# One core, a vision tower with routed experts: token rows kept in a ring of ten buffers and routed four images at a time

## The chip, the cores and the metric

The program runs on one core of a Trainium2 chip. The metric is the device time of one execution in microseconds (us). The engines are TensorE (PE in the rows; PEld is its loading of weights), VectorE (DVE), ScalarE (ACT), GpSimd (POOL) and SyncE (SP), which mostly issues DMAs.

## What is computed

64 images of 3 x 224 x 224 go through one block: patches are embedded, a layer norm with gain and offset, causal attention with twelve heads on the normalised tokens, and a mixture of experts on the normalised sum. Everything is float32. Cut to what matters here:

```python
h = tok(x)                                    # 197 tokens an image, 192 wide, layer norm
h = h + attention(layernorm(h))
h = h + ffn(layernorm(h)).reshape(...)

def ffn(h):                                   # all N = 64 * 197 tokens in one list
    pc = softmax(h @ Wsc + bsc)               # 4 common experts
    route_c, pmax_c = argmax(pc), max(pc)
    dropped = rank of a token among those of its expert, by pmax_c, >= N / 4
    common = expert[route_c](h) * pmax_c / pmax_c
    pu = softmax(h @ Wsu + bsu)               # 4 unique experts
    unique = expert_u[argmax(pu)](h) * max(pu) / max(pu)
    return common + dropped * unique
```

## The kernel before

The program has three stages, one behind the other: `attention` (embedding, attention, second norm, router), `common` (the common experts, 53 tiles of 256 rows sorted by expert) and `unique`. The change is in `attention` alone.

There an image is 200 rows (197 tokens and padding), held as 100 partitions x 2. Work is a software pipeline of 71 steps (`run_steps`, IMAGES + LAST): in step n each engine runs a list written out by hand (`step` in its block), in which `i(k)` is image n - k. Nothing is reordered: an engine that waits holds all that is behind it in its list. Image j is embedded in step j, its queries are made in step j+2, scores follow until j+6, its row set is made in j+6 (`residual`, `norm3_rows`), its router logits in j+7 (`router`, `add_router_bias`).

- A step begins on ScalarE with `n1_hi`, `exps`, `norm1_rows` and `patches_hi` (L815, the split of the patches into two parts); VectorE makes the low part in `patches_lo` (L972).
- The first norm: `sum_rows` and `stats1` on VectorE, at the end of its list; `root(i(1), 0)` (L1288, L1290), first in GpSimd's list; `norm1_rows` on ScalarE; `affine` (L1299, L1302) on GpSimd; `stats2`.
- At the head of the next step VectorE makes `s_n1t_lo` (L1041), for which TensorE's query matmuls (`qk`, L174) wait.
- GpSimd's other work: the sums of the rotary products (L1313), masks (`causal`, L1323), roots of the second and third norm, and the low part of a chunk of expert weights (`chunk_lo_part`, L1333). 56 chunks are split on the way, one a step from step 7, through two buffers `w_raw` and two `w_part`, and stored in `w_parts`.

The way of a token row to its place by expert: `residual` and `norm3_rows` fill one of two `packed` buffers (normalised row and residual, with columns for two scales and a number between). SP stores it to DRAM (`expert_in`, `store_rows`). Images are routed in batches, `BATCHES`, of eight at first and 4, 2, 2 at the end. At the end of a batch VectorE runs `batch_logits`, a step later `batch_softmax` (in the middle of its list) and `batch_argmax` (at its end), a step later `batch_places` (at its end): some thirty small instructions on all tiles of the batch, chained by `link` where one needs the one before. They give each row its place in the sorted list (`plan["pos_c"]`). The scales and numbers go to DRAM apart (`store_meta`). Four steps behind the batch, one image a step (`turn_of`), SP loads an image's rows back into one of three `stage` buffers (`load_stage`), and GpSimd scatters them to `sorted_rows` with two indirect DMAs, one a tile (`sort_rows`, L1353), at the end of its list. Behind the last step the rest of the images follow, then four tails of empty rows behind the ends of the experts' lists (L553, once `ends_ready` is set), and the tables of `common`.

## Time and profile before

| | |
|---|---|
| three runs | 2280.63 us median (2276.98 to 2286.22) |
| profiled execution | 2288.61 us, its span 2286.9 |
| busy: PE, DVE, ACT, POOL | 80%, 67%, 43%, 53% of the span |
| bytes moved by DMA | 331.82 MB, 145 GB/s in the mean |
| `attention` | to about 1475 us of the span |

The page counts busy time of each engine over the whole span, which holds three stages. A timeline gives an instruction's start and length in us from the span's start, its line, its tile names (buffer numbers left out), shapes, and in brackets the idle time of its engine before it with the one that released it. A median of runs and a profiled execution are two measurements; durations below are all of the one profiled execution.

### The profile page before, as it was taken

To read this page: it belongs to the slowest core of one execution; us is meant where nothing else is said; L and a number is where in the kernel's file an instruction comes from. 1 tells how busy PE (TensorE), PEld (TensorE's weight loads), DVE (VectorE), ACT (ScalarE), POOL (GpSimd) and SP (SyncE) were. 2 spreads that over 40 slices of the span, in tenths; PEclk is the share of its full clock that TensorE was granted. 3 is DMA by queue.
4 is the path that set the end of the run, shared out by engine and by line. 5 is a ranking of instruction groups with operands and counts; after the bars stand their busy time and mean duration, and the time that the engine had idled before them with its cause. 6 is when DMAs were issued, how large, how long until landed. Compare 5 with 4: busy or idle time off the path is not lost. (4 is left out here: it accounts for less than half of the span.)

```text
span 2286.9 us, 54320 instructions
## 1 busy us (share of the span) xinstructions
PE 1828.2 (80%) x18557; PEld 1643.3 (72%) x18557; DVE 1532.7 (67%) x3836; ACT 977.1 (43%) x2042; POOL 1215.3 (53%) x1593
## 2 busy tenths in 40 slices
PE   2799989989889889889898885056799889893886
PEld 2688868777777777777777764055798878883876
DVE  3578877777777777777777764265678556662564
ACT  2356656656556556556555542011232223231222
POOL 3456656767757767666667634201123656622553
PEclk9799989989989989989999975568899999996998
DMA  2446555656656656666666543531122542414542
GB/s 89 116 140 177 167 150 174 202 166 198 206 153 201 202 159 202 188 181 189 183 189 203 157 120 104 175 108 39 47 72 79 169 161 73 166 54 161 129 106 49
DMA packets 175345, 331.82 MB, mean 145 GB/s; under 512 B 53105, under 2 KB 120666, under 8 KB 175092
## 3 DMA queue, kind: packets, MB, share of 16 engines
q1 hardware_dynamic: 132372, 247.84, 37.0%
q0 software_dynamic: 25696, 40.79, 6.6%
q10 hardware_dynamic: 17024, 39.96, 5.1%
q8 instruction: 143, 2.34, 0.4%
q14 instruction: 110, 0.90, 0.1%
HBM read 374.57 MB, written 124.64 MB: 218 GB/s over the span
## 5 line engine op out<-in xcount | busy, mean ns | idle before, releaser
L1077 DVE TENSOR_REDUCE s_row_max<-psum 100x4 f32<-100x800 f32 (+2 forms) x320 | 282.7, 900 | 71.5 <-PE psum L653 70.1
L1561 POOL DMA_INDIRECT out_rows<-s_c_y,s_c_idx_out x106 | 104.3, 984 | 355.6 <-DVE s_c_y L1771 335.5
L897 ACT ACTIVATE s_p_k<-psum 100x800 f32<-100x800 f32 (+2 forms) x320 | 240.7, 777 | 83.6 <-PE psum L681 83.6
L1323 POOL TENSOR_SCALAR_AFFINE_SELECT s_p_k<-s_p_k 100x400 f32<-100x400 f32 (+2 forms) x320 | 193.9, 616 | 141.7 <-ACT s_p_k L897 141.6
L174 PE MATMUL psum<-s_w_hi,s_n1t_hi 128*100 128x384 f32 (+1 forms) x512 | 170.0, 332 | 104.1 <-DVE s_n1t_lo L1041 93.3
L174 PE MATMUL psum<-s_wemb_hi,s_x_hi 128*100 128x192 f32 x768 | 209.9, 273 | 37.5 <-DVE s_x_lo L972 34.4
L1288 POOL TENSOR_TENSOR s_rstd<-s_var_eps,s_minus_half 100x2 f32<-100x2 f32 x192 | 135.5, 706 | 188.9 <-DVE s_var_eps L1022 187.8
L1712 ACT CAST s_c_xt<-psum 128x512 fp32r<-128x512 f32 x53 | 31.1, 586 | 414.1 <-issue 274.6
L175 PE MATMUL psum<-s_wemb_lo,s_x_hi 128*100 128x192 f32 x768 | 204.2, 266 | 0.0
L176 PE MATMUL psum<-s_wemb_hi,s_x_lo 128*100 128x192 f32 x768 | 203.7, 265 | 0.0
L174 PE MATMUL psum<-s_c_w,s_c_act_hi 128*128 128x192 f32 x636 | 178.6, 281 | 21.2 <-DVE s_c_y L1771 21.2
L174 PEld LDWEIGHTS psum<-s_w_hi,s_n1t_hi 128*100 128x100 f32 x512 | 89.4, 175 | 124.8 <-DVE s_n1t_lo L1041 102.7
L175 PE MATMUL psum<-s_c_w,s_c_act_hi 128*128 128x192 f32 x636 | 176.3, 277 | 0.0
L176 PE MATMUL psum<-s_c_w,s_c_act_lo 128*128 128x192 f32 x636 | 176.0, 277 | 0.0
L174 PEld LDWEIGHTS psum<-s_wemb_hi,s_x_hi 128*100 128x100 f32 x768 | 137.7, 179 | 45.3 <-issue 32.2
L1313 POOL TENSOR_TENSOR s_qk_rot<-s_roped 100x192 f32<-100x192 f32 x256 | 162.6, 663 | 10.2 <-DVE s_roped L1053 10.2
L175 PE MATMUL psum<-s_w_lo,s_n1t_hi 128*100 128x384 f32 (+1 forms) x512 | 159.4, 311 | 0.0
L1353 POOL DMA_INDIRECT sorted_rows<-s_stage,s_pos_common x128 | 132.0, 1031 | 51.3 <-issue 33.1
L176 PE MATMUL psum<-s_w_hi,s_n1t_lo 128*100 128x384 f32 (+1 forms) x512 | 159.1, 311 | 0.0
L1053 DVE TENSOR_TENSOR s_roped<-psum,s_turns 100x768 f32<-100x768 f32 x128 | 122.5, 957 | 42.9 <-PE psum L176 38.3
L1723 ACT ACTIVATE s_c_act<-psum,s_c_b 128x256 f32<-128x256 f32 x318 | 124.2, 487 | 63.1 <-PE psum L1617 49.5
L174 PEld LDWEIGHTS psum<-s_c_w,s_c_act_hi 128*128 128x128 f32 x636 | 124.0, 195 | 27.0 <-DVE s_c_y L1771 27.0
(259 smaller groups left out, 6316.3 us busy)
## 6 DMA issues: line engine op xcount, KB each, us to landing
s_c_w<-w_parts ACTq DMA_DIRECT2D x53, 1536.0 KB
s_c_w<-w_parts ACTq DMA_DIRECT2D x53, 1152.0 KB
s_x_in<-in_x SPq DMA_DIRECT2D x64, 600.0 KB, 7.9
s_u_w<-w_parts ACTq DMA_DIRECT2D x19, 1536.0 KB
s_q_stack<-qk_dram SPq DMA_DIRECT2D x384, 75.0 KB
s_k_stack<-qk_dram SPq DMA_DIRECT2D x384, 75.0 KB
s_c_rows<-sorted_rows SPq DMA_DIRECT2D x53, 452.0 KB, 3.4
expert_in<-s_packed SPq DMA_DIRECT2D x64, 353.1 KB
```

The lines of the kernel that those rows point to most:

```text
L174: eng.matmul(out, a_hi, b_hi, start=first, stop=False)
L175: eng.matmul(out, a_hi, b_lo, start=False, stop=False)
L176: return eng.matmul(out, a_lo, b_hi, start=False, stop=last)
L897: ins = act.activation(dst.rearrange("p (s a) q -> p a s q", a=2), t_banks[:, :, at0:at0 + (b - a) * n].rearrange("p a (s q) -> p a s q", ...
L1053: dve.tensor_tensor(roped[t][:].rearrange("p a (x n) -> p a x n", n=CH), src.unsqueeze(1).to_broadcast([T, 2, parts, CH]), turns_sb[:, t]. ...
L1077: ins = dve.tensor_reduce(rmax[at.u % 2][:, t, 0:HEADS].rearrange("p (a s) -> p a s", a=2)[:, :, a:b], s_banks[:, :, at0:at0 + (b - a) * n ...
L1288: pool.tensor_tensor(rstd[n][:], var_eps[n][:], half[:], ALU.pow).then_inc(root_done[n], 1)
L1313: ins = pool.tensor_tensor(dst[:, :, a], r[:, 0, :, a], r[:, 1, :, 1 - a], ALU.add)
L1323: ins = pool.affine_select(out=d, in_=d, compare_op=ALU.is_ge, fill=0.0, base=0, pattern=[[0, 2 * (b - a)], [1, T]], channel_multiplier=-1)
L1353: pool.indirect_dma_start(sorted_rows, bass.IndirectOffsetOnAxis(ap=plan["pos_c"][:, g:g + 1], axis=0), stage[j % STAGES][:, t, :], None, ...
L1561: pool.indirect_dma_start(out, bass.IndirectOffsetOnAxis(ap=idx_out[n % 2][:, i:i + 1], axis=0), y[n % 2][:, i, :], None, bounds_check=NRO ...
L1723: ins = act.activation(act_f[n % 2][:, f, :], l1_bank[k][:, i, :], ACT.Gelu, bias=b1b[n % 2][:, f:f + 1])
```

## The change

Rows stay on chip until their places are known. `packed` is a ring of ten buffers (`HELD`) instead of two; VectorE and GpSimd write scales and numbers into it, GpSimd scatters out of it, and SP stores a row set once, complete, two steps before its scatter's step. `store_meta`, `load_stage` and the `stage` buffers are gone. `x_in`, `w_raw` and `w_part` are one buffer each instead of two, `xn` is gone (the first norm works in `h_new`), and `tail` lies on the embedding's weights and is set at the end.

Batches are of four images. Their routing is cut into eight pieces, of which a step runs two, at two places of VectorE's list: before `row_max(i(3), 0)` and before `sum_rows(i(0), 1)` (`pieces`). The instructions are those of the three old functions: piece 0 is the softmax's sums, reciprocal and product; 1 its maxima, reciprocal and the scales (`s_meta` before, now into the ring); 2 the first three of the argmax; 3 its fourth and the two masks (`s_mask`, `s_hot_u`); 4 the keys; 5 the scans, the carry and the offsets; 6 the three on `s_ahead`; 7 the places. The last three batches go faster (`FAST`). GpSimd's two scatters of a step stand apart, behind the roots of the second and the third norm; image j is scattered in step j + 15 (the last ones sooner). `batch_exp` moves to the end of ScalarE's list; on SP `store_chunk`, `load_chunk` and `load_x` head the list.

```diff
-BATCHES = [(8 * b, 8) for b in range(7)] + [(56, 4), (60, 2), (62, 2)]
+BATCHES = [(4 * b, 4) for b in range(15)] + [(60, 2), (62, 2)]
 GROUPS = 2 * max(c for _, c in BATCHES)
-STAGES = 3
+HELD = 10
+FAST_FROM = 59
...
-        x_in = [buf(f"x_in{i}", [128, KIN, ROWS]) for i in range(2)]
+        x_in = buf("x_in", [128, KIN, ROWS])
...
-        xn = buf("xn", [T, 2, C])
...
-        packed = [buf(f"packed{i}", [T, 2, ROW]) for i in range(2)]
+        held = buf("packed", [T, HELD, 2, ROW])
+        packed = [held[:, i] for i in range(HELD)]
...
-        tail = buf("tail", [128, 2, ROW])
-        stage = [buf(f"stage{i}", [T, 2, ROW]) for i in range(STAGES)]
-        w_raw = [buf(f"w_raw{i}", [128, WC]) for i in range(2)]
-        w_part = [buf(f"w_part{i}", [128, 2, WC], F32R) for i in range(2)]
+        tail = wemb[0][:].rearrange("p k c -> p (k c)")[:, 0:2 * ROW].bitcast(F32).rearrange("p (n c) -> p n c", n=2)
+        w_raw, w_part = buf("w_raw", [128, WC]), buf("w_part", [128, 2, WC], F32R)
...
+        def ready_step(b):
+            return sum(BATCHES[b]) - 1 + LAST + (2 if fast(b) else 4)
+
         turn_of = []
         for j in range(IMAGES):
             before = turn_of[j - 1] if j else 0
-            earliest = sum(BATCHES[batch_of(j)]) - 1 + LAST + 4
-            turn_of.append(max(earliest, before + (1 if before < IMAGES else j % 2)))
+            turn_of.append(max(ready_step(batch_of(j)) + 1, before + (1 if before < IMAGES else j % 2)))
+
+        def prefix_step(b):
+            return sum(BATCHES[b]) - 1 + LAST + (2 if fast(b) else 3)
...
-                    wait(sp, xlo_done, at, 1, -1)
-                    sp.dma_start(x_in[at.u % 2][:], x[at.n:at.n + 1].rearrange("b p k t -> (b p) k t"))\
-                        .then_inc(x_loaded[at.u % 2], 16)
+                    wait(sp, xlo_done, at, 1, 0)
+                    sp.dma_start(x_in[:], x[at.n:at.n + 1].rearrange("b p k t -> (b p) k t")).then_inc(x_loaded, 16)
...
-                def store_rows(at):
-                    if at is None:
-                        return
-                    wait(sp, n2_done, at, 1, 1)
+                def store_rows(j):
+
+                    b = batch_of(j)
+                    sp.wait_ge(scaled, b + 1)
+                    sp.wait_ge(ids_set, j + 1)
+                    sp.wait_ge(n2_done, j + 1)
                     rows = expert_in.rearrange("(b t p) c -> b p t c", b=IMAGES, t=2)
-                    sp.dma_start(rows[at.n:at.n + 1].rearrange("b p t c -> (b p) t c"), packed[at.u % 2][:])\
-                        .then_inc(rows_stored[at.u % 2], 16)
...
-                def load_stage(j):
...
+                    sp.dma_start(rows[j:j + 1].rearrange("b p t c -> (b p) t c"), packed[j % HELD])\
+                        .then_inc(rows_stored[j % HELD], 16)
...
-                    sp.wait_ge(chunk_lo, c + 1)
...
+                        sp.wait_ge(chunk_lo, c)
+                    sp.dma_start(w_raw[:], w_experts[c:c + 1].rearrange("q p n -> (q p) n")).then_inc(chunk_in, 16)
...
-                    sp.wait_ge(chunk_lo, c + 3)
+                    sp.wait_ge(chunk_lo, c + 1)
...
                 def step(s):
                     i = s.image
-                    store_rows(i(7))
+                    store_chunk(Step(s.n - 1))
+                    load_chunk(s)
                     load_x(i(-1))
-                    load_chunk(s)
                     store_qk(i(2))
                     place_max(i(4))
                     load_stacks(i(2))
-                    store_chunk(s)
                     for j in range(IMAGES):
-                        if turn_of[j] == s.n + 1:
-                            load_stage(j)
-                    store_meta(ending(s.n - LAST - 2))
-                sp.wait_ge(plan_set, 2)
-                sp.dma_start(sorted_rows[NULL_AT:NULL_AT + TS].rearrange("(p n) c -> p n c", n=2), tail[:])\
+                        if turn_of[j] == s.n + 2:
+                            store_rows(j)
+                run_steps(step)
+                for j in range(IMAGES):
...
-                    prefix(ending(at.n - 2))
+                    for b in range(len(BATCHES)):
+                        if prefix_step(b) == at.n + LAST:
+                            prefix(b)
...
-                    wait(act, h_done, at, 1, 0)
-                    normalised(at, 0, xs, xn, norm1)
+                    wait(act, bn[2], at, 1, -5)
+                    normalised(at, 0, xs, h_new[at.h], norm1)
...
-                    act.wait_ge(chunk_in[p], (c - p) * 8 + 16)
-                    act.wait_ge(chunk_out[p], (c - p) * 8 + 16)
-                    act.copy(w_part[p][:, 0, :], w_raw[p][:]).then_inc(chunk_hi, 1)
+                    act.wait_ge(chunk_in, 16 * c + 16)
+                    if c > 0:
+                        act.wait_ge(chunk_out, 16 * c)
+                    act.copy(w_part[:, 0, :], w_raw[:]).then_inc(chunk_hi, 1)
...
-                    batch_exp(ending(s.n - LAST - 1))
...
                     chunk_hi_part(s)
                     norm3_rows(i(6))
+                    batch_exp(ending(s.n - LAST))
...
-                    wait_dma(dve, rows_stored, at, 16, back=2)
-                    dve.tensor_tensor(h1[at.u % 2], m_rows, h_new[at.h][:], ALU.add).then_inc(m_read, 1)
+                    if at.n >= HELD:
+                        k = (at.n - HELD) // HELD + 1
+                        dve.wait_ge(rows_stored[at.n % HELD], 16 * k)
+                        dve.wait_ge(sorted_in[at.n % HELD], 32 * k)
+                    dve.tensor_tensor(h1[at.n % HELD], m_rows, h_new[at.h][:], ALU.add).then_inc(m_read, 1)
...
+                def batch_piece(b, piece):
...
+                    if piece == 1:
+                        link(dve.tensor_reduce(each(pmax, n), by_set(prob, n), AX.X, ALU.max))
+                        link(dve.reciprocal(each(total, n), each(pmax, n)))
+                        for at, k, c in runs_of(b):
+                            ins = dve.tensor_tensor(held[:, at:at + c, :, META:META + SETS],
+                                                    pmax[:, 2 * k:2 * (k + c), :].rearrange("p (b t) s -> p b t s", t=2),
+                                                    total[:, 2 * k:2 * (k + c), :].rearrange("p (b t) s -> p b t s", t=2),
+                                                    ALU.mult)
+                        ins.then_inc(scaled, 1)
+                    if piece == 2:
...
+                    if piece == 3:
+                        link(dve.tensor_tensor(by_set(wgt, n), by_set(wgt, n), over(top, n), ALU.is_equal))
...
+                    if piece == 4:
...
+                    if piece == 5:
...
+                    if piece == 6:
...
+                    if piece == 7:
...
+                SLOW = {(1, 0): (0,), (1, 1): (1,), (2, 0): (2,), (2, 1): (3,), (3, 0): (5,), (3, 1): (6,), (4, 0): (7,),
+                        (4, 1): (4,)}
+                FAST = {(1, 0): (0, 1, 2), (1, 1): (3, 4), (2, 1): (5, 6, 7)}
+
+                def pieces(n, slot):
+
+                    for b in range(len(BATCHES)):
+                        after = n - (sum(BATCHES[b]) - 1 + LAST)
+                        for piece in (FAST if fast(b) else SLOW).get((after, slot), ()):
+                            batch_piece(b, piece)
 
                 def step(s):
                     i = s.image
...
-                    batch_softmax(ending(s.n - LAST - 1))
                     stats2(i(1))
...
                     sum_rows(i(0), 0)
+                    pieces(s.n, 0)
+                    batch_logits(ending(s.n - LAST))
                     row_max(i(3), 0)
+                    pieces(s.n, 1)
                     sum_rows(i(0), 1)
                     stats1(i(0))
-                    batch_logits(ending(s.n - LAST))
-                    batch_argmax(ending(s.n - LAST - 1))
-                    batch_places(ending(s.n - LAST - 2))
...
-                    pool.tensor_tensor(xn[:], xn[:], g, ALU.mult).then_inc(gamma_done, 1)
+                    h = h_new[at.h][:]
+                    pool.tensor_tensor(h, h, g, ALU.mult).then_inc(gamma_done, 1)
                     wait(pool, gamma_done, at, 1, 1)
-                    wait(pool, bn[2], at, 1, -5)
-                    pool.tensor_tensor(h_new[at.h][:], xn[:], b, ALU.add).then_inc(h_done, 1)
+                    pool.tensor_tensor(h, h, b, ALU.add).then_inc(h_done, 1)
...
+                def number_rows(at):
+
+                    if at is None:
+                        return
+                    wait(pool, n2_done, at, 1, 1)
+                    pool.tensor_scalar(packed[at.n % HELD][:, :, META + 2], numbers[:], float(2 * at.n * T), None, ALU.add)\
                         .then_inc(ids_set, 1)
...
+                def sort_rows(j, t):
+
+                    if t == 0:
+                        pool.wait_ge(pos_ready, batch_of(j) + 1)
+                        pool.wait_ge(ids_set, j + 1)
+                    g = 2 * j + t
+                    pool.indirect_dma_start(sorted_rows, bass.IndirectOffsetOnAxis(ap=plan["pos_c"][:, g:g + 1], axis=0),
+                                            packed[j % HELD][:, t, :], None, bounds_check=LIST - 1,
+                                            oob_is_err=False).then_inc(sorted_in[j % HELD], 16)
...
                     causal(i(5), 0)
                     root(i(1), 1, n1_done)
+                    sort_turn(s.n, 0)
                     causal(i(5), 1)
+                    number_rows(i(7))
                     root(i(6), 2, n2_done)
+                    sort_turn(s.n, 1)
                     chunk_lo_part(s)
                     causal(i(5), 2)
-                    number_rows(ending(s.n - LAST))
-                    for j in range(IMAGES):
-                        if turn_of[j] == s.n:
-                            sort_rows(j)
```

## Rows read from the trace of the kernel before

**Rows 1.** Page, part 2: TensorE's busy tenths in 40 slices of the span.

```profile
PE   2799989989889889889898885056799889893886
```

**Rows 2.** Timeline of ScalarE: split of the patches; start us, us, line, out<-in, shapes.

```profile
198.93 1.18 ACT L815 CAST s_x_hi<-s_x_in 128x1200 fp32r<-128x1200 f32 x1
...
289.85 1.18 ACT L815 CAST s_x_hi<-s_x_in 128x1200 fp32r<-128x1200 f32 x1
...
378.52 1.18 ACT L815 CAST s_x_hi<-s_x_in 128x1200 fp32r<-128x1200 f32 x1
...
436.07 1.18 ACT L815 CAST s_x_hi<-s_x_in 128x1200 fp32r<-128x1200 f32 x1
...
1284.78 1.18 ACT L815 CAST s_x_hi<-s_x_in 128x1200 fp32r<-128x1200 f32 x1
```

**Rows 3.** Timeline of TensorE, a clean step; in brackets idle time before, and releaser.

```profile
251.93 0.42 PE L174 MATMUL psum<-s_w_hi,s_n1t_hi 128*100 128x384 f32 x1 [0.90 <-DVE s_n1t_lo L1041]
```

**Rows 4.** Busy time by stretch: PE, PEld, DVE, ACT, POOL, then PEclk, DMA.

```profile
200.00:290.00 90.00, 85.00 (x1054) 74.06 (x1044) 75.51 (x181) 60.23 (x122) 61.45 (x91) 1.00 0.62 174
436.00:532.00 96.00, 82.64 (x930) 71.22 (x922) 72.38 (x184) 52.81 (x106) 64.78 (x89) 0.91 0.62 178
```

**Rows 5.** Timeline of GpSimd and VectorE around the scatters of one step.

```profile
451.29 1.12 POOL L1353 DMA_INDIRECT sorted_rows<-s_stage,s_pos_common  x1 [0.33 <-DVE s_var_eps L1022]
...
453.74 0.73 POOL L1288 TENSOR_TENSOR s_rstd<-s_var_eps,s_minus_half 100x2 f32<-100x2 f32 x1
...
456.95 1.41 DVE L972 TENSOR_TENSOR s_x_lo<-s_x_in,s_x_hi 128x1200 fp32r<-128x1200 f32 x1 [1.46 <-ACT s_x_hi L815]
```

**Rows 6.** Timeline of GpSimd in a clean step.

```profile
244.84 0.85 POOL L1323 TENSOR_SCALAR_AFFINE_SELECT s_p_k<-s_p_k 100x200 f32<-100x200 f32 x2 [1.38 <-ACT s_p_k L897]
246.95 0.69 POOL L1288 TENSOR_TENSOR s_rstd<-s_var_eps,s_minus_half 100x2 f32<-100x2 f32 x1 [1.26 <-DVE s_var_eps L1022]
...
249.36 1.00 POOL L1333 TENSOR_TENSOR s_w_part<-s_w_raw,s_w_part 128x384 fp32r<-128x384 f32 x1 [1.45 <-ACT s_w_part L919]
...
251.55 0.69 POOL L1288 TENSOR_TENSOR s_rstd<-s_var_eps,s_minus_half 100x2 f32<-100x2 f32 x1 [0.70 <-DVE s_var_eps L1022]
```

**Rows 7.** Timeline of VectorE in the same clean step.

```profile
247.82 1.20 DVE L1077 TENSOR_REDUCE s_row_max<-psum 100x10 f32<-100x1000 f32 x1 [0.76 <-PE psum L653]
249.84 0.36 DVE L1009 TENSOR_TENSOR s_xs<-psum,s_tok_table 100x192 f32<-100x192 f32 x1 [0.82 <-PE psum L176]
```

**Rows 8.** Timeline of VectorE and GpSimd: the batch of four, images 56 to 59.

```profile
1368.05 0.25 DVE L1160 RECIPROCAL s_total<-s_total 100x16 f32<-100x16 f32 x1
...
1368.72 1.09 POOL L1323 TENSOR_SCALAR_AFFINE_SELECT s_p_k<-s_p_k 100x1000 f32<-100x1000 f32 x1 [4.33 <-ACT s_p_k L897]
...
1369.14 0.69 DVE L1166 TENSOR_TENSOR s_meta<-s_pmax,s_total 100x16 f32<-100x16 f32 x1
...
1378.38 0.55 POOL L1323 TENSOR_SCALAR_AFFINE_SELECT s_p_k<-s_p_k 100x400 f32<-100x400 f32 x1
1378.40 0.57 DVE L1186 TENSOR_TENSOR s_hot_u<-s_wgt,s_valid 100x32 f32<-100x32 f32 x1
```

**Rows 9.** The line of the scatters: duration ns min/median/max, first and last start.

```profile
L1353 POOL DMA_INDIRECT sorted_rows<-s_stage,s_pos_common x128: 988/997/1270, 373.9 to 1458.7; - x128
```

**Rows 10.** The tile x_in: its loads, us from issue to landing.

```profile
DMA to landing us min/median/max: 3.3/7.9/9.8
```

**Rows 11.** Timeline of ScalarE and GpSimd, one step behind the last image's start.

```profile
1380.09 0.81 ACT L897 ACTIVATE s_p_k<-psum 100x800 f32<-100x800 f32 x1
...
1384.10 0.57 POOL L1323 TENSOR_SCALAR_AFFINE_SELECT s_p_k<-s_p_k 100x400 f32<-100x400 f32 x1
```

**Rows 12.** Timeline of VectorE and GpSimd at the end of the stage.

```profile
1436.15 0.14 DVE L1437 TENSOR_SCALAR s_tables<-s_few_rows 1x1 int32<-1x1 int32 x1
...
1458.67 0.99 POOL L1353 DMA_INDIRECT sorted_rows<-s_stage,s_pos_common  x1 [0.30 <-issue]
1474.93 0.44 POOL L1580 MEMSET s_c_empty<- 128x410 uint32 x1 [15.27 <-POOLq L1388]
```

More of the change, by code:

```diff
@@ L219, in attention @@
         used = []
-        sorted_in = [sem(f"sorted_in{i}") for i in range(STAGES)]
+        sorted_in = [sem(f"sorted_in{i}") for i in range(HELD)]
         def sem(name):
@@ L284, in attention @@
         top, total, pmax = (buf(n, [T, GROUPS, SETS]) for n in ("top", "total", "pmax"))
[L285 to L286 removed]
+        numbers, number_i = buf("numbers", [T, 2]), buf("number_i", [T, 2], I32)
         order = buf("order", [T, EXPERTS])
@@ L316, in attention @@
         minus_set, ones_in, ms, pad_set = sem("minus_set"), sem("ones_in"), sem("set_once"), sem("pad_set")
-        x_loaded = [sem(f"x_loaded{i}") for i in range(2)]
+        x_loaded = sem("x_loaded")
         xhi_done, xlo_done, emb_split = sem("xhi_done"), sem("xlo_done"), sem("emb_split")
@@ L351, in attention @@
         scaled, mask_ready, prefix_done, pos_ready = sem("scaled"), sem("mask_ready"), sem("prefix_done"), sem("pos_ready")
-        meta_stored = [sem("meta_stored0"), sem("meta_stored1")]
-        ends_ready, tails_in = sem("ends_ready"), sem("tails_in")
-        staged = [sem(f"staged{i}") for i in range(STAGES)]
+        ends_ready, tails_in, tail_set = sem("ends_ready"), sem("tails_in"), sem("tail_set")
         m_read, o_read = sem("m_read"), sem("o_read")
@@ L411, in _ @@
                 sp.dma_start(identity[:], ident).then_inc(const_loaded, 16)
-                for i in range(2):
-                    sp.dma_start(w_raw[i][0:1, 0:1], ident[0:1, 0:1]).then_inc(chunk_out[i], 16)
                 sp.dma_start(table[:], tok_rows).then_inc(const_loaded, 16)
@@ new lines, in batch_piece @@
+                    a = ahead[:, 0:n, :]
+                    if piece == 0:
+                        dve.wait_ge(exp_out, b + 1)
+                        link(dve.tensor_reduce(each(total, n), by_set(prob, n), AX.X, ALU.add))
+                        link(dve.reciprocal(each(total, n), each(total, n)))
+                        link(dve.tensor_tensor(by_set(prob, n), by_set(prob, n), over(total, n), ALU.mult))
+                    if piece == 1:
[7 more added lines that the diff above has]
+                        ins.then_inc(scaled, 1)
@@ L1358, in step, with sort_turn @@
+                def sort_turn(n, t):
+                    for j in range(IMAGES):
+                        if turn_of[j] == n:
+                            sort_rows(j, t)
                 def step(s):
```

237 lines of the change are left out of this document (90 added, 147 removed).

## The prediction

> **What bounds the kernel now.** I read the page first: TensorE is busy for eight or nine tenths of nearly every slice up to slice 24, at about 1370 us, and falls to nothing in slice 26 [rows 1]. The change touches only the stage before that fall (64 images in 71 steps), so I then read the timeline of ScalarE at the split of the patches, which happens once a step: its starts give each step's length [rows 2]. Three kinds of step come out. From 198.93 to 289.85 five steps take 90.92 us, 18.18 each: everything is in them but the routing of a batch and the scatters. From 378.52 to 436.07 three steps take 57.55 us, 19.18 each: these have two scatters each. And from 289.85 to 1284.78 the 48 steps take 994.93 us, 20.73 each: the steps in which VectorE routes eight images make up the difference.
>
> The clean step is TensorE's. It idles once in it, 0.90 us, until VectorE's `s_n1t_lo` [rows 3]. VectorE reaches that instruction only after `sum_rows(i(0), 1)` and `stats1`, which wait for the last embedding matmul; so whatever makes `sum_rows(i(0), 1)` late lengthens the step one for one. The granted clock is 1.00 (2.4 GHz) in a stretch of clean steps, 0.91 in the mean where a batch is routed [rows 4].
>
> **Scatters.** In a step with scatters GpSimd does both at its end, each about 1.0 us with some 0.3 us before it; they hold it from 450.96 to 453.7, so that the root of the first norm, which in a clean step starts after 0.70 us of idling [rows 6], starts at 453.74. Behind it are queued `norm1_rows` and `patches_hi` on ScalarE, so VectorE idles 1.46 us before `s_x_lo` [rows 5]. That is the 1.00 us between 18.18 and 19.18. The change puts the first behind the second norm's root and the other behind the third's. There GpSimd idles in a clean step: 1.38 us until the next mask, 1.26 until the next root, 1.45 until the low part of the weights [rows 6]. One scatter with its issue is 1.3 to 1.45 us, so each fills its gap to within 0.1; `number_rows`, two elements a row, lies between nothing and the 0.55 us of a mask of 400 [rows 8]; it goes into the 1.26. I take the scatters at nothing, gain 1.00 us a step; if the gaps are taken by something else, up to that 1.00 comes back. `causal(5, 1)` and the low part are queued behind the moved scatters; they feed the next step's TensorE work, some 8 us later. The waits in front of the scatters are met a step earlier (`pos_ready`) or by the note of the same step (`ids_set`). No load to `stage` is waited for any more, and 353 KB a step need not be moved.
>
> **Routing.** A batch of eight put its argmax and its places between `stats1` and `s_n1t_lo`, exposed in full. Now a batch of four is eight pieces, two a step: slot 0 ahead of `row_max(i(3), 0)`, slot 1 ahead of `sum_rows(i(0), 1)`. VectorE idles there 0.76 and 0.82 us in a clean step [rows 7]. The pieces' lengths come from the one batch of four of the trace (56 to 59), with 0.03 us between chained instructions [rows 8]: reciprocals 0.25, four scans 0.66, and the reductions and products of 1367.8 to 1379.4, 12 in all, 0.17 to 0.26 but for the two below. So, by step of the cycle of four (pieces by number):
> - step A: piece 7 and the logits, 0.4 + 0.45, of which 0.1 overlaps; piece 4, 0.47. Both covered.
> - step B: piece 0, 0.76; piece 1, 0.75. Covered, if nothing holds them up.
> - step C: piece 2, 0.80; piece 3, 0.65. Covered likewise.
> - step D: piece 5, 1.05; piece 6, 0.70. 0.13 over in slot 0, nearly 0 in slot 1. TensorE's two prefix matmuls fall here too, exposed; each is at most the 0.42 us of one over 384 columns [rows 3], and they overlap: 0 to 0.84, I take 0.25.
> ScalarE's `batch_exp` (64 elements; the exponential over 800 takes 0.81 [rows 11]) now stands ahead of `n1_hi`, whose result `s_n1t_lo` needs: 0 to 0.4, I take 0.15, in step A.
>
> But something does hold them up. VectorE's product into `s_meta` took 0.69 us, where the reciprocal before it on as many elements took 0.25: it began at 1369.14 inside GpSimd's mask of 1368.72 to 1369.81 and ended just after it. `s_hot_u`, 0.57 for half as many elements as a 0.23 product, ended likewise with the mask of 1378.38 [rows 8]. In slot 1, which opens at 249.02, GpSimd runs the low part of a chunk, 249.36 to 250.36 [rows 6], in all steps with a chunk (7 to 62). So an elementwise product that begins after 249.36 waits till 250.36, then perhaps for the next mask (0.54). In B the product of piece 1 comes at 249.48: 0.5 us late at `sum_rows`. In C the second product of piece 3 comes at about 249.35: even chance, 0.4. In D the second and third products of piece 6 lie in it: 1.2. In A piece 4 ends its first product before it: 0. Sum of a cycle: A 0.15, B 0.5, C 0.4, D 1.2 + 0.25 = 2.5 us, 0.62 a step. **A step of 18.18 + 0.62 = 18.80 us.** The bounds of this term: 0.15 a step if no product meets the low part (A 0.15, D 0.4), 1.2 a step if each slot 1 is held to the end of low part and mask.
>
> **The rule on descriptors.** All 128 scatters took 0.99 to 1.27 us on GpSimd [rows 9], those beside VectorE's routing of eight among them, so I leave them at that. The Trainium skill, page "SBUF — State Buffer", section "SBUF: two separate sides", says that GpSimd cannot write the descriptors of its DMAs while VectorE runs an fp32 SBUF-to-SBUF operation of the kind that takes the shared port pair; the second scatter, now beside the pieces, would then be stretched. No scatter of this trace shows it; it is the fourth rival below.
>
> **Single buffers.** `x_in` is now one buffer: SP's `load_x` waits for `patches_lo` of the same step, and store_qk, place_max and the stack loads are queued behind it on SP. Split and `patches_lo` are 1.18 + 1.41 [rows 2, 5], with up to 0.5 between them for the rope products, 3.1; the issue is 0.45 and the load lands in 7.9 us, at most 9.8 [rows 10]: 11.5 to 13.4 us after the start of one split, with the next 18.2 after it. Cover 4.8 us at worst; cost nothing. What is queued behind it on SP waits for `qk_hi` and `qk_lo`, which VectorE reaches after `patches_lo`. `w_raw` and `w_part` are single too; their store and load now stand at the head of SP's step, ahead of `load_x`, where the load stood behind it before. The store of a row set waits for notes made 2 steps before, and the ring's slot (residual of image j+10, step j+16) for a scatter of step j+15, issued some 15 us ahead: nothing. At the start GpSimd clears ten row sets instead of two, eight times about 1 us (as its 384-wide operation [rows 6]), while the first loads run; 0, or 8 at most.
>
> **After the last image.** From 1284.78 on, three things go: the rest of the last batch of eight (argmax and places; such a batch costs (994.93 - 48 x 19.18)/6 = 12.4 us in all, nearly all of it in steps that follow); 1.8 us of the softmax of batch 56 to 59 ahead of `s_rden` (1368.05 to 1369.83) [rows 8]; and masks that wait behind the scatters. The mask of 1384.10 started 3.2 us after the exponentials' end with four scatters ahead of it [rows 11]; one more did so, two had half as many ahead. 12 + 1.8 + 3.2 + 3.0 + 1.5 is 21; the small pieces and pairs of scatters give 4 back: gain 17. Behind the last step the scatters went on to 1459.66, one load and one scatter at a time, while VectorE's tables were done at 1436.29 [rows 12]. Now ten scatters remain, with all rows in place. Six need nothing more from VectorE; the last four follow the last places, which VectorE does ahead of the tables, and at 1.3 us each take about as long as the tables, as do SP's tails behind `ends_ready`: about 1436.5. What lies between the last scatter and the next stage (15.3 us, to 1474.93) stays. Gain 23 us; 18 if tails or stores of rows end later.
>
> **Sum**, against the profiled execution, 2288.61 us (span 2286.9): 48 steps at 18.80 are 902.4, gain 92.5; five steps before 289.85 already have pieces, loss 3; end of the images, gain 17; end of the stage, gain 23. 129.5 off: 2159.1. The median of the three runs, 2280.63, is 8 below the profiled one, so **2151 us**.
>
> **Rivals.**
> 1. The pieces are covered (0.15 a step; VectorE gets ahead of the low part): 0.47 less in 53 steps is 25: 2126. For it: all instructions of slot 1 before 249.36 are free. Against: the two stretched products.
> 2. Slot 1 is held to the end (1.2 a step), or step D, where TensorE would idle 0.90 + 1.4 us, loses its clock as the routing steps do: 0.09 of 96 us, with three such steps in it, is 2.9 us each [rows 4], 0.7 a step of the cycle. 0.58 to 0.7 x 53 = 31 to 37 more: 2182 to 2188.
> 3. The scatters stay on the path in part, since GpSimd's gaps are the same size as they are: 0.4 a step, 21 more: 2172.
> 4. The descriptors wait for VectorE: at most the two products of a slot 1, 0.5 a step: 2177.
> 5. Slower: the one `x_in` makes a loop, split, `patches_lo`, SP, load, split. It sets the step when the load takes over 18.18 - 3.55 = 14.6 us. At 18 us a step is 21.55, 53 steps cost 0.82 more each than now, 43, and the 40 gained at the end are gone: from there it is slower. With the chunk's store and load ahead of it in the queue, each as slow as it, that is 20 us (twice the longest): 23.55 a step, 149 - 40 = 109 more than now, 2390. Against: 9.8 was the longest.
> 6. The change does not do what it says: `residual` stalls on the ring, a step waits for the scatter of the step before it. It would need 15 us more than a scatter takes; each us beyond it costs 53, so 2.4 us make it 2280, as before.
>
> **Chances.** Forecast 0.55, rival 1 0.14, 2 0.13, 3 0.08, 4 0.03, 5 0.04, 6 0.03. The range takes in rivals 1 to 4 with the slack of the end terms: 2118 to 2190. Faster by over 0.5% (11 us, about what a measurement of this kernel can tell from no change): 0.93 (1 to 4 and the forecast); within: 0.03 (6); slower: 0.04 (5).
>
> **What would show it.** Split starts 18.7 to 18.9 us apart from step 18 on, with a cycle of four; `s_x_lo` without the 1.46 us wait; scatters inside GpSimd's gaps; products of pieces 1, 3 and 6 stretched to the end of `s_w_part`; TensorE idle 0.9 to 2.4 us before the query matmuls; the next stage some 23 us earlier after the last `residual`. Wrong it would be by a wait for `x_in` or `w_raw` on ScalarE, by `residual` waiting for `sorted_in`, or by a clock below 0.95 in the images' steps.

## The result, and the profile after

The changed kernel takes 2208.32 us (median of four runs, 2198.86 to 2212.70) beside 2280.12 of the kernel before: a ratio of 0.9676, interval 0.9639 to 0.9714. It is faster, as forecast, but by 72 us where 129 were forecast; 2208 lies above the range of 2118 to 2190.

The profiled execution took 2212.70 us (span 2210.9). Of the page, part 2 (beside [rows 1]), TensorE's busy tenths and granted clock in 40 slices:

```profile
PE   3789999998999989999899984266898888984886
...
PEclk8799999999999999999999965587999999996998
```

The fall at the end of the stage has moved from slice 26 (from 1429 us) to slices 25 and 26 (1326 to 1437 us). The row of the clock is too coarse for what follows: its 9 stands for 0.90 or more.

Timeline of ScalarE, the split of the patches, as in [rows 2]: image 15 (where the scatters begin) and image 63.

```profile
292.47 1.18 ACT L798 CAST s_x_hi<-s_x_in 128x1200 fp32r<-128x1200 f32 x1
...
1241.31 1.19 ACT L798 CAST s_x_hi<-s_x_in 128x1200 fp32r<-128x1200 f32 x1
```

Between them lie 948.84 us, where the kernel before took 994.93 [rows 2]: a step went from 20.73 to 19.77 us. The forecast was 18.80. Busy time by stretch says how the steps of one cycle of four stand (steps B, C, D, A of the prediction); columns as in [rows 4], the granted clock is the third number from the end:

```profile
766.34:786.00 19.66, 17.36 (x214) 15.10 (x213) 18.04 (x44) 12.18 (x25) 14.95 (x21) 1.00 0.58 168
786.00:804.20 18.20, 17.28 (x214) 15.00 (x213) 16.28 (x43) 12.19 (x26) 14.96 (x21) 1.00 0.63 184
804.20:823.97 19.77, 17.39 (x216) 15.10 (x215) 18.28 (x47) 12.17 (x25) 14.94 (x21) 1.00 0.70 199
823.97:843.81 19.84, 18.80 (x214) 15.83 (x213) 16.23 (x43) 12.33 (x26) 14.62 (x21) 0.92 0.65 180
292.47:1241.31 948.84, 868.23 (x10202) 747.08 (x10201) 825.06 (x2068) 586.29 (x1165) 720.24 (x1008) 0.95 0.62 177
```

Step C is a clean step here, 18.20 us with two scatters in it. B and D are 1.5 us longer at full clock: they wait. A waits for nothing more than C does, and yet takes 19.84: its clock is 0.92, so TensorE's same 214 matmuls take 18.80 us instead of 17.28. Such slow steps follow the waiting ones, after B as after D: C keeps its clock in three of the twelve cycles, this one among them, and takes 19.5 to 21.1 us in the other nine. Over the 48 steps the mean clock is 0.95.

The wait, in the timeline of TensorE (beside [rows 3]), ahead of the query matmuls at the end of step B, of C, of D:

```profile
784.39 0.42 PE L175 MATMUL psum<-s_w_hi,s_n1t_hi 128*100 128x384 f32 x1 [2.30 <-DVE s_n1t_lo L1023]
...
802.59 0.42 PE L175 MATMUL psum<-s_w_hi,s_n1t_hi 128*100 128x384 f32 x1 [0.92 <-DVE s_n1t_lo L1023]
...
822.36 0.42 PE L175 MATMUL psum<-s_w_hi,s_n1t_hi 128*100 128x384 f32 x1 [2.38 <-DVE s_n1t_lo L1023]
```

What holds `s_n1t_lo` back stands in slot 1. Timelines of ScalarE, GpSimd and VectorE (beside [rows 6, 7]) there, step B first, then C, and a line of D:

```profile
779.85 0.50 ACT L902 CAST s_w_part<-s_w_raw 128x384 fp32r<-128x384 f32 x1
...
779.66 1.09 POOL L1335 DMA_INDIRECT sorted_rows<-s_packed,s_pos_common  x1 [0.65 <-issue]
780.79 1.01 POOL L1318 TENSOR_TENSOR s_w_part<-s_w_raw,s_w_part 128x384 fp32r<-128x384 f32 x1
781.74 0.54 POOL L1309 TENSOR_SCALAR_AFFINE_SELECT s_p_k<-s_p_k 100x400 f32<-100x400 f32 x1
...
780.59 1.80 DVE L1152 TENSOR_TENSOR s_packed<-s_pmax,s_total 100x8 f32<-100x8 f32 x2
782.32 0.34 DVE L991 TENSOR_TENSOR s_xs<-psum,s_tok_table 100x192 f32<-100x192 f32 x1
...
799.32 1.10 POOL L1335 DMA_INDIRECT sorted_rows<-s_packed,s_pos_common  x1 [0.65 <-issue]
800.46 1.02 POOL L1318 TENSOR_TENSOR s_w_part<-s_w_raw,s_w_part 128x384 fp32r<-128x384 f32 x1
...
799.87 0.19 DVE L1168 TENSOR_TENSOR s_mask<-s_wgt,s_valid 100x32 bf16<-100x32 f32 x1
799.98 0.18 DVE L1170 TENSOR_TENSOR s_hot_u<-s_wgt,s_valid 100x32 f32<-100x32 f32 x1
...
818.51 1.72 DVE L1195 TENSOR_TENSOR s_ahead<-s_ahead,s_mask 100x32 f32<-100x32 f32 x1
```

In B the product into the held rows begins at 780.59, inside the scatter, 0.20 us ahead of the low part. It ends only when the low part and the mask behind it are done, at 782.3; `sum_rows` (`s_xs`) starts then. It has eight elements a row (the row joins it with a second one of 0.15 us, which follows it). In C two products of 32 elements begin 0.55 and 0.66 us after the scatter does and take 0.19 and 0.18 us. In D the third product of piece 6 does as in B.

The rest of a step is as forecast. The scatters lie in GpSimd's gaps (1.09 from 779.66, 0.65 behind the root's last instruction), and `s_x_lo` follows the rope without the idle 1.46 us of [rows 5]. Their durations, and the landing of the loads of `x_in` (beside [rows 9, 10]):

```profile
L1335 POOL DMA_INDIRECT sorted_rows<-s_packed,s_pos_common x128: 988/1071/1270, 301.6 to 1381.3; - x128
...
DMA to landing us min/median/max: 3.5/5.2/8.7
```

The end of the stage, timeline of GpSimd (beside [rows 12]):

```profile
1381.28 0.99 POOL L1335 DMA_INDIRECT sorted_rows<-s_packed,s_pos_common  x1 [0.30 <-issue]
1401.11 0.44 POOL L1572 MEMSET s_c_empty<- 128x410 uint32 x1 [18.85 <-POOLq L1380]
```

### The profile page after: what moved, and what is told of

Same layout as the page of the kernel before. It is cut to its first block and busy times, and to the rows that moved or that the text cites. A ratio compares the mean times of both kernels' runs of the same rounds, so it can differ in the third digit from the quotient of the medians.

```text
span 2210.9 us, 54471 instructions
## 1 busy us (share of the span) xinstructions
PE 1825.6 (83%) x18571; PEld 1639.2 (74%) x18571; DVE 1597.6 (72%) x4035; ACT 989.2 (45%) x2049; POOL 1266.9 (57%) x1653
## 5 line engine op out<-in xcount | busy, mean ns | idle before, releaser
L175 PE MATMUL psum<-s_wemb_hi,s_x_hi 128*100 128x192 f32 x768 | 206.5, 269 | 36.7 <-DVE s_x_lo L954 33.9
L1299 POOL TENSOR_TENSOR s_qk_rot<-s_roped 100x192 f32<-100x192 f32 x256 | 185.3, 755 | 2.8 <-DVE s_roped L1035 2.8
L1335 POOL DMA_INDIRECT sorted_rows<-s_packed,s_pos_common x128 | 136.8, 1069 | 79.0 <-issue 78.7
L176 PE MATMUL psum<-s_w_lo,s_n1t_hi 128*100 128x384 f32 (+1 forms) x512 | 164.3, 321 | 0.0
L177 PE MATMUL psum<-s_w_hi,s_n1t_lo 128*100 128x384 f32 (+1 forms) x512 | 164.0, 320 | 0.0
```

Of the source, the lines that this page charges most:

```text
L175: eng.matmul(out, a_hi, b_hi, start=first, stop=False)
L176: eng.matmul(out, a_hi, b_lo, start=False, stop=False)
L177: return eng.matmul(out, a_lo, b_hi, start=False, stop=last)
L1299: ins = pool.tensor_tensor(dst[:, :, a], r[:, 0, :, a], r[:, 1, :, 1 - a], ALU.add)
L1335: pool.indirect_dma_start(sorted_rows, bass.IndirectOffsetOnAxis(ap=plan["pos_c"][:, g:g + 1], axis=0), packed[j % HELD][:, t, :], None, b ...
```

## The experiments

All against the kernel before, in the same session each; "48 steps" is the mean from the split of image 15 to that of image 63, "idle" what TensorE idles ahead of the query matmuls behind a slot 1 with piece 1 or 6, "clock" the mean granted one over the 48 steps, all from the profiles.

| kernel | median us | ratio, interval | 48 steps | idle | clock |
|---|---|---|---|---|---|
| before | 2280.12 | | 20.73 | | 0.95 |
| changed | 2208.32 | 0.9676, 0.9639 to 0.9714 | 19.77 | 2.3 | 0.95 |
| e1_moved_products | 2143.13 | 0.9394, 0.9355 to 0.9433 | 18.29 | 0.97 | 1.00 |
| e2_filled_idle | 2199.24 | 0.9659, 0.9628 to 0.9689 | 19.45 | 2.3 | 0.97 |
| e3_lo_part_last | 2273.53 | 0.9974, 0.9953 to 0.9995 | 21.12 | 2.2 to 2.6 | 0.92 |
| e4_scatters_last | 2211.73 | 0.9722, 0.9688 to 0.9756 | 19.57 | 1.4 to 1.5 | 0.98 |
| e5_before_scatters_moved | 2255.08 | 0.9919, 0.9893 to 0.9945 | 20.23 | | 0.95 |
| e6_filled_long_idle | 2172.15 | 0.9548, 0.9528 to 0.9567 | 18.97 | 1.0 to 1.1 | 1.00 |
| e7_late_without_port | 2184.81 | 0.9587, 0.9550 to 0.9624 | 19.34 | 2.1 | 0.97 |
| e8_moved_products_scatters_last | 2192.52 | 0.9644, 0.9624 to 0.9664 | 19.39 | 0.97 | 1.00 |
| e9_high_part_early | 2269.41 | 0.9963, 0.9943 to 0.9983 | 21.02 | 1.7 to 2.6 | 0.92 |
| e10_half_as_late | 2166.17 | 0.9502, 0.9474 to 0.9530 | 18.84 | 1.4 | 0.98 |

**The late products.** e1 takes the two out of slot 1:

```
 if piece == 1:
     ...
+if piece == 8:
     for at, k, c in runs_of(b):
         ins = dve.tensor_tensor(held[...], ...)      # the product of piece 1
...
+if piece == 9:
     link(dve.tensor_tensor(a, a, mask16[:, 0:n, :], ALU.mult))
-SLOW = {..., (2, 0): (2,),   ..., (4, 0): (7,),   (4, 1): (4,)}
+SLOW = {..., (2, 0): (8, 2), ..., (4, 0): (9, 7), (4, 1): (4,)}
```

> The changed kernel, with two products of the routing taken out of slot 1: the product of piece 1 (written into the held rows) goes ahead of piece 2 in the next step's slot 0, the last product of piece 6 ahead of piece 7 likewise. Nothing else differs; the work is the same. Theory (the product that starts just ahead of the low part waits for the low part and the mask, 1.72 us instead of 0.2, TensorE then idles 2.3 us instead of 0.92 and loses its clock in the step that follows): every step goes to 18.2 to 18.3 us, the clock stays at 1.00, 48 steps x 1.5 us = 72 us less than the changed kernel: 2136 us (2126 to 2146). Rival 1 (the moved scatters or the single buffers hold the steps): within 10 us of the changed kernel, 2200 to 2212. Rival 2 (the products only meet another GpSimd operation in slot 0): idle 1.4 to 2.3 us in the steps of slots 2 and 4, 2165 to 2200.

2143.13, within the theory's range, and the fastest kernel of the study. Busy time of a cycle B to A, and of the 48 steps:

```profile
728.11:746.43 18.32, 17.35 (x214) 15.08 (x213) 16.34 (x42) 12.18 (x25) 14.94 (x21) 1.00 0.62 186
746.43:764.63 18.20, 17.31 (x214) 15.03 (x213) 16.39 (x45) 12.18 (x26) 14.89 (x21) 1.00 0.65 192
764.63:783.01 18.38, 17.41 (x216) 15.14 (x215) 16.57 (x46) 12.18 (x26) 14.94 (x21) 1.00 0.70 200
783.01:801.19 18.18, 17.20 (x214) 14.95 (x213) 16.25 (x44) 12.32 (x26) 14.92 (x21) 1.00 0.66 190
289.81:1167.59 877.78, 830.72 (x10202) 721.55 (x10201) 787.27 (x2068) 586.39 (x1165) 715.47 (x1008) 1.00 0.66 192
```

The same work, two products of some 0.2 us in another place, and the steps of the cycle are 18.2 to 18.4 us at full clock. Neither the scatters nor the single buffers hold a step.

**The clock.** e2 and e6 leave the products late and fill idle time of TensorE:

```
     scores_t(i(6), 3)
+    if any(s.n - (f + c - 1 + LAST) in (1, 3) for f, c in BATCHES[:14]):     # e6: in (2, 4)
+        for _ in range(5):
+            pe.matmul(q_bank[0][0:T, 384:512], identity[0:T, 0:T], identity[0:T, :], ...)
     qk(i(2), 0)
```

> The changed kernel, with five matmuls of 128 columns whose result nobody reads, ahead of the query matmuls in the steps in which pieces 1 and 6 run (some 1.1 to 1.5 us of TensorE work, inside its idle time of 2.3 us). The product stays late. Theory (half of the excess of a step is the clock, which falls because of the long idle time): steps with a late product stay at 19.6 us, the steps behind them go from 19.8 to 18.2, mean 18.9, 48 x 0.8 = 39 us less than the changed kernel: 2169 us (2160 to 2180). Rival (the clock falls for another reason, as the whole load): no gain, 2203 to 2225, with half clock as before in the records.

2199.24, only 9 us less and outside both ranges. The edit had missed its mark: the query matmuls stand at the head of TensorE's next step, so the useless ones fell into the 0.92 us of the steps without a late product. One step later they lie where they were meant to:

> The changed kernel with the five useless matmuls of e2_filled_idle (1.1 us of TensorE work), one step later: there they stand in the idle time that the late product causes, 2.3 us, where in e2_filled_idle they stood in that of the other steps, 0.92 us. Theory (the long idle times take the clock down): steps with a late product stay at 19.6 us, those behind them go to 18.2, the clock is near 1.00, mean step 18.95: 36 us less than the changed kernel, 2172 (2162 to 2185). Rival (it is only the sum of work that counts, in whichever step): as e2_filled_idle, 2199, with half clock of 1.0 us a step. Rival 2 (the lateness is not what takes the clock): 2208 or more.

2172.15, within the theory's range. (That its 2172 is met to the microsecond is partly luck: the kernel before took 2273.51 us in that session, 6.6 less than beside the changed kernel.) Busy time of one cycle B to A, and of the 48 steps:

```profile
747.53:767.20 19.67, 18.64 (x224) 16.24 (x223) 18.03 (x44) 12.17 (x25) 14.95 (x21) 1.00 0.67 195
767.20:785.41 18.21, 17.30 (x214) 15.01 (x213) 16.26 (x43) 12.18 (x26) 14.97 (x21) 1.00 0.62 185
785.41:805.20 19.79, 18.66 (x226) 16.25 (x225) 18.28 (x47) 12.18 (x25) 14.94 (x21) 1.00 0.66 193
805.20:823.37 18.17, 17.17 (x214) 14.91 (x213) 16.15 (x43) 12.32 (x26) 14.86 (x21) 1.00 0.59 178
291.41:1202.04 910.63, 862.84 (x10443) 750.00 (x10442) 823.55 (x2068) 586.48 (x1166) 715.84 (x1008) 1.00 0.63 185
```

B and D are as long as in the changed kernel, 19.7 us; C and A are clean. So the changed kernel's 19.77 us divide into 18.29 (e1), 0.68 for the lateness itself (18.97 - 18.29), and 0.80 for the clock that it takes away (19.77 - 18.97).

e7 and e10 make lateness from other work: the kernel of e1 with useless reductions, which wait for nobody. e7 makes about as much as the changed kernel has, e10 less than half of it.

```
     pieces(s.n, 1)
+    for f, c in BATCHES[:14]:
+        if s.n - (f + c - 1 + LAST) in (1, 3):
+            for _ in range(6):                                               # e10: range(3)
+                link(dve.tensor_reduce(each(top, 2 * c), by_set(prob, 2 * c), AX.X, ALU.max))
     sum_rows(i(0), 1)
```

> The kernel of e1_moved_products (no product waits) with six useless reductions of 0.21 us, chained, at the end of slot 1 in the steps of pieces 1 and 6, some 1.45 us: VectorE is as late in every second step as in the changed kernel, but by work that never waited for GpSimd. Theory (lateness alone, from whatever cause, makes the idle time and takes the clock down): idle 2.3 us, half clock back in the steps behind, step 19.7: 2208 us (2198 to 2218). Rival (the clock fell for something that goes with the wait for the port): 0.72 us a step more than e1_moved_products and the clock at 1.00: 2143 + 34 = 2177.

> The kernel of e7_late_without_port with three useless reductions instead of six. Six made VectorE 1.17 us late in every second step (idle 2.14 instead of 0.97 us) and brought 1.0 us of half clock a step; three should make it 0.45 late, idle 1.4 us. Theory (the clock falls only behind idle times much longer than that, as the kernel before kept it at 1.00 with 1.42): clock 1.00, steps 0.22 longer than in e1_moved_products in the mean: 2143 + 48 x 0.22 = 2154 (2146 to 2158). Rival (the clock's share grows evenly with the lateness): 0.17 us more a step, 0.4 us of half clock a step, 2162 (2159 to 2168).

Busy time of the 48 steps, e7 and then e10:

```profile
293.95:1222.17 928.22, 853.35 (x10202) 736.95 (x10201) 817.18 (x2212) 586.39 (x1165) 717.51 (x1008) 0.97 0.61 182
...
289.62:1194.00 904.38, 844.71 (x10202) 731.56 (x10201) 805.29 (x2140) 586.43 (x1166) 718.00 (x1008) 0.98 0.64 186
```

e7's 2184.81 lies between the theory (from 2198) and the rival (2177), but the rival had the clock at 1.00 and it is 0.97: the loss of clock is back without any wait for GpSimd. Of the 1.05 us a step above e1, 0.58 is lateness (1.17 in every second step), the other 0.47 clock. Its idle time is 2.1 us, not 2.3; whether that is all that keeps it below 2208 is not shown. In e10 the rival was right and the theory wrong: with 1.4 us of idle time in every second step the clock is 0.98, and of the 0.55 us a step above e1 only 0.22 are lateness.

None of the three lengths of lateness that were run costs only itself: for each us of it, the 48 steps lost 2.5 (e10), 1.8 (e7) and 2.2 us (changed kernel).

**The scatters' places.** e4 puts both scatters back to the end of GpSimd's list in the changed kernel, e8 in e1, and e5 moves them in the kernel before, where the routing stays in lumps:

```
     root(i(1), 1, n1_done)
-    sort_turn(s.n, 0)                 # e5, before.py: + here, and + below
     causal(i(5), 1)
     ...
     root(i(6), 2, n2_done)
-    sort_turn(s.n, 1)
     chunk_lo_part(s)
     causal(i(5), 2)
+    sort_turn(s.n, 0)                 # e5: - at the end
+    sort_turn(s.n, 1)
```

> The changed kernel, with both scatters of a step at the end of GpSimd's list again, as before the change. Theory (their place was worth about 1.00 us a step): the root of the first norm waits for them in every step; steps without a late product cost 1.0 us more, those with one 0.5 more, the clock as now: about 0.7 us x 48 = 34 us more than the changed kernel, 2242 us (2228 to 2256). Rival (the place of the scatters is worth nothing beside the late products): 2200 to 2215. If the scatters themselves hold the products in slot 1, the products are free now: below 2200.

> The kernel of e1_moved_products, with both scatters at the end of GpSimd's list (as e4_scatters_last). Theory (the places of the scatters are worth 1.00 us a step, and e4_scatters_last gained as much because its late products waited less: 0.87 instead of 1.73 us): step 18.29 to 19.2, clock 1.00, 46 us more than e1_moved_products: 2189 (2180 to 2200). Rival (the places are worth nothing, as e4_scatters_last against the changed kernel would have it): 2143.

> The kernel before, with one part of the change alone: the two scatters of a step go to the places that the change gives them, one behind the second norm's root, one behind the third's; the routing stays in lumps of eight at the end of VectorE's step, so no routing product stands beside the second scatter. Theory (the places are worth 1.00 us in a step with scatters when nothing of VectorE's waits there): 19.18 goes to 18.2 to 18.3 in the steps without a batch, less in those with one; 36 to 48 steps by 1.0: 36 to 48 us less than the kernel before, 2232 to 2244. Rival (the gaps of GpSimd are as long as the scatters, so part of them stays on the path): 0.4 us left a step, 2250 to 2262.

e8 gives the price: 19.39 - 18.29 = 1.10 us a step, the 1.00 of the prediction. The wait of [rows 5] is back in it, in the timeline of VectorE:

```profile
814.82 1.41 DVE L954 TENSOR_TENSOR s_x_lo<-s_x_in,s_x_hi 128x1200 fp32r<-128x1200 f32 x1 [1.42 <-ACT s_x_hi L798]
```

e4's 2211.73 is what its rival said, not its theory. It shows why the price can't be seen in the changed kernel: without a scatter ahead of it the low part comes earlier and alone, and the late product waits for that only. Timelines of GpSimd and VectorE, e4, a step B:

```profile
771.94 1.01 POOL L1318 TENSOR_TENSOR s_w_part<-s_w_raw,s_w_part 128x384 fp32r<-128x384 f32 x1 [1.44 <-ACT s_w_part L902]
772.90 0.55 POOL L1309 TENSOR_SCALAR_AFFINE_SELECT s_p_k<-s_p_k 100x400 f32<-100x400 f32 x1
...
772.10 0.94 DVE L1152 TENSOR_TENSOR s_packed<-s_pmax,s_total 100x8 f32<-100x8 f32 x2
```

0.94 us instead of 1.80; so the moved scatter cost in lateness and clock about what it gained on GpSimd. In e5 half the gain is missing: it is 0.50 us a step. The scatters now stand in the middle of GpSimd's list and wait there for their rows to come back from memory, 76.5 us in 31 waits (16.3 in 7 before). Line of the scatters, idle time ahead of them:

```profile
  DMA s_stage<-expert_in: 76.5, 31
```

Of these waits 23, 52.5 us, lie in the 48 steps. The steps that begin with images 34 and 35 have no such wait and no routing, and take 18.2 us; the one of image 43, with a wait of 3.29 us, takes 19.55. So the waits eat a part of the gain; how much of the missing half they are is not shown. In the changed kernel no scatter waits for a load, since the rows stand in the ring.

**When a product waits.** e3 and e9 each change one place:

```
e3, GpSimd:  -chunk_lo_part(s)             e9, ScalarE:  +chunk_hi_part(s)
              causal(i(5), 2)                             exps(i(5), 2)
             +chunk_lo_part(s)                           -chunk_hi_part(s)
```

> The changed kernel, with GpSimd's low part of the chunk behind the mask causal(5, 2) instead of ahead of it. The product of pieces 1 and 6 then meets the mask (0.55 us) first, then the low part (1.01 us), again without a pause between them. Theory A (a waiting VectorE instruction gets through at the end of the operation that holds it): late by 0.5 us instead of 1.5, idle 1.4 us, a length at which the kernel before kept its clock at 1.00; step 18.4 us, 2144 us (2135 to 2155). Theory B (GpSimd's operations that follow without a pause hold it through all of them): as late as now, 2203 to 2215.

> The changed kernel with one instruction of ScalarE moved: the high part of a chunk (0.50 us) goes ahead of the exponentials of unit 2 instead of behind them, so the low part on GpSimd has its input some 1.5 us earlier, at 12.4 instead of 14.0 us of the step, well before the second scatter begins (13.3); its place behind that scatter, and so its start, stay the same. Theory A (once GpSimd's next instruction has its input, the port is as good as taken while the scatter ahead of it still runs; a VectorE product that begins then waits until GpSimd pauses): the products that begin at 13.62 to 14.2 and run free now, in the steps of pieces 3 and 4 too, wait till about 16.0: idle 2.2 us or more in every step with a chunk, steps of 20.5 to 21.2: 2245 to 2280, like e3_lo_part_last. Theory B (a product waits only if it cannot end before the low part begins at 14.44): the four steps as in the changed kernel, 2200 to 2215.

Both are nearly as slow as the kernel before, e3 beyond either theory. In both, GpSimd's instruction behind the scatter has its input earlier: in e3 it is the mask, whose exponentials end some 0.4 us before the high part of the chunk, and in e9 the high part itself begins 1.4 us before the scatter. In the changed kernel it ends 0.7 us into the scatter (779.85 + 0.50 above). Step A, the same product at the same 0.35 us of its scatter, changed kernel:

```profile
838.86 1.09 POOL L1335 DMA_INDIRECT sorted_rows<-s_packed,s_pos_common  x1 [0.65 <-issue]
839.99 1.01 POOL L1318 TENSOR_TENSOR s_w_part<-s_w_raw,s_w_part 128x384 fp32r<-128x384 f32 x1
...
839.05 0.50 ACT L902 CAST s_w_part<-s_w_raw 128x384 fp32r<-128x384 f32 x1
...
839.21 0.18 DVE L1175 TENSOR_TENSOR s_keys<-s_mask,s_pmax 100x32 f32<-100x32 bf16 x1
```

and e9:

```profile
871.54 1.09 POOL L1335 DMA_INDIRECT sorted_rows<-s_packed,s_pos_common  x1 [0.65 <-issue]
872.66 1.01 POOL L1318 TENSOR_TENSOR s_w_part<-s_w_raw,s_w_part 128x384 fp32r<-128x384 f32 x1
...
870.12 0.51 ACT L902 CAST s_w_part<-s_w_raw 128x384 fp32r<-128x384 f32 x1
...
871.89 1.84 DVE L1175 TENSOR_TENSOR s_keys<-s_mask,s_pmax 100x32 f32<-100x32 bf16 x1
```

0.18 against 1.84 us, though the low part starts 0.8 us after the product in both. What differs is the time at which its input was there: theory A of e9. All four steps of the cycle are late in e3 and e9, and the clock is 0.92.

The theory does not hold for every instruction that can stand behind a scatter. Timelines of VectorE and GpSimd, kernel before, at the end of a batch of eight:

```profile
499.01 0.16 DVE L1022 TENSOR_SCALAR s_var_eps<-s_mv 100x2 f32<-100x2 f32 x1
500.23 1.00 POOL L1353 DMA_INDIRECT sorted_rows<-s_stage,s_pos_common  x1 [0.30 <-issue]
500.88 0.22 DVE L1216 TENSOR_TENSOR s_ahead<-s_ahead,s_mask 100x64 f32<-100x64 f32 x1
501.25 0.73 POOL L1288 TENSOR_TENSOR s_rstd<-s_var_eps,s_minus_half 100x2 f32<-100x2 f32 x1
```

Here the root behind the scatter has its input 1.7 us before the product begins, and the product runs free. What waited in these runs stood ahead of the low part or of the mask; what sets the root apart (two elements a row, the first instruction of GpSimd's next step) was not tried.

## Why the prediction was wrong, point by point

The forecast's 129.5 us against 75.9 measured, term by term of its sum:

- **48 steps: 92.5 forecast, 46.1 measured.** This is the step that failed: "A step of 18.18 + 0.62 = 18.80 us". The 0.62 was meant as lateness alone, and the lateness came out near it, 0.68 us, with 0.11 more between e1 and the clean 18.18. That it came so near is partly luck, for it was made up differently: B had 0.5 where 1.4 came, C 0.4 where none came, D 1.45 and 1.4, A 0.15 and none. What the sum lacked is the clock: it took idle times of up to 2.4 us before the query matmuls at full clock, and they cost 0.80 us a step more, 38 us in the 48 steps. The view was there: [rows 4] has 0.91 where batches were routed. It was spent on rival 2 alone, for step D, and there as an "or" to the longer wait. Its clock half is what came, behind B as well as behind D, at 0.80 us a step where it had 0.7; the wait of 1.2 us in the mean did not. The rest of the way from its 2188 to 2208 is mostly the 0.17 us a step of lateness and of e1 (8 us) and the end of the stage (10 us, below). The sign that the prediction gave, a clock below 0.95, shows in single steps (0.92 in A), not in the mean (0.95).
- **The scatters: 1.00 us a step.** Right as a price (e8, 1.10), and steps with two scatters of 18.2 us stand in the trace. That they would be hidden for nothing was half the truth: "the gaps are taken by something else" held for VectorE instead. The scatter moved into slot 1 makes the late products later (e4).
- **The stretched products.** Right that the low part and the mask hold them, and for pieces 1 and 6; wrong for piece 3. Mis-sized is B: "0.5 us late at `sum_rows`" was 1.4, since the product waits for the low part and for the mask. And that "all instructions of slot 1 before 249.36 are free", which spoke for rival 1, does not hold: the product of B began ahead of the low part. A small one: by its own terms slot 0 of D is 0.29 us over (1.05 against 0.76), not 0.13; in e1, D is 0.2 us longer than C and A.
- **The rule on descriptors** (rival 4). The Trainium skill, page "SBUF — State Buffer", section "SBUF: two separate sides", has GpSimd wait with its descriptors while VectorE runs an operation in a mode that takes the shared port pair. The scatters took 988/1071/1270 ns, 0.07 us more than before in the median: VectorE waited, not they. By the same section, of an operation of VectorE with two inputs in SBUF and one of GpSimd that reads SBUF, the one that starts first holds the port pair and the other waits. Here the trace differs from that as far as it goes: the product began 0.20 us ahead of the low part, though inside the scatter, and it was the product that waited.
- **Steps before image 15: 3 forecast, 2.6 lost.** Right.
- **After the last image: 17 + 23 = 40 forecast, 30.4 measured** (1474.93 - 1284.78 [rows 2, 12] against 1401.11 - 1241.31). To the start of the last scatter 33.9 came; behind it 3.6 were lost again, 19.8 us to the next stage instead of 16.3. So three things are short: VectorE's tables were done 12.9 us earlier, not 17 (1379.90 - 1241.31 against 1436.29 - 1284.78), the last scatter ended 2.4 us behind them, not with them, and "What lies between the last scatter and the next stage" did not stay. GpSimd's idle time there is 18.7 to 20.4 us in all kernels with the ring, and 15.3 and 14.3 in the two without it. No run was made on any of the three; what they are stays open.
- **The stages behind.** The last 2.0 of the 75.9 us lie there; from the start of the next stage to the end the profiles of this study differ by more than that (804 to 813 us).
- **Single buffers, ring** (rivals 5, 6). Right: loads of `x_in` land in at most 8.7 us, `s_x_lo` and the split wait for none, and e1 runs clean steps with all of it.

## What to carry to other kernels

Price lateness on the engine that bounds the kernel together with its clock: here each us of it cost about two, and a few useless matmuls in the idle time gave half of the loss back (e6). When work is moved into the gaps of two engines at once, set their timelines side by side: two gaps that are free alone can hold operations that exclude each other, and two products of 0.2 us in another place were worth 65 us. A gain that an undo doesn't show (e4) may be there and cancelled.

## What the runs showed of the hardware

A VectorE product of two SBUF operands (eight to 32 elements a row) that begins while an indirect DMA still runs on GpSimd waits when the low part or the mask that GpSimd runs next has had its input for 0.24 us or more: it then takes 1.2 to 2.2 us, through that instruction and often the next. The earliest that waited began 0.35 us after the scatter did; at 0.30 us one ran free in the same run (e9). The same products take 0.2 us if that input is not yet there or came at most 0.11 us before, and those of the kernel before took 0.2 to 0.3 us with the root next. And TensorE's granted clock fell to its lower level (1.2 GHz) at times with no more than 1.4 us of idle time in every second step ahead of the query matmuls (e10), and stayed at 2.4 GHz over the 48 steps with 0.97 in each (e1).
